# Transposing attention probabilities by DMA instead of on TensorE

### What is the reference?

```python
def _L1_xattn_ref(latents, context, Wq, Wk, Wv, Wo):
    N_HEADS, HEAD_DIM, N_KV_HEADS, N_GROUPS = 32, 128, 4, 8
    hidden_states = jnp.concatenate([context, latents], axis=1)
    q = (latents @ Wq).reshape(b, q_len, N_KV_HEADS, N_GROUPS, HEAD_DIM)
    k = (hidden_states @ Wk).reshape(b, kv_len, N_KV_HEADS, HEAD_DIM)
    v = (hidden_states @ Wv).reshape(b, kv_len, N_KV_HEADS, HEAD_DIM)
    scores = jnp.einsum('bqhgd,bkhd->bhgqk', q, k) * scale
    attn = jax.nn.softmax(scores.astype(jnp.float32), axis=-1)
    out = jnp.einsum('bhgqk,bkhd->bqhgd', attn, v)
    return out.reshape(b, q_len, N_HEADS * HEAD_DIM) @ Wo
```

### What was edited?

VectorE's row maximum is negated by GpSimd. GpSimd no longer scales the whole row of probabilities: ScalarE writes the fp16 hi half in rows, with the scale folded in, and VectorE the lo half. GpSimd copies the 32 tail columns of hi twice behind lo, so the second tensor has 640 columns (512 of lo, 32 tail columns of lo, twice 32 of hi, 32 zeros). SP transposes both tensors by DMA into the buffers that PV reads. PV of a pair runs at the end of the next pair's first item. PSUM bank 4, which held the transposes, becomes a third bank for the filler, the filler's portions are handed out by another rule, and the loads of SP are placed between the transposes by item.

```diff
-    return 0 if n == 0 else min((13 * n + 6) // 4, STEPS)
+    pairs = 13 * (n // 2 + n % 2) // 2
+    return 0 if n == 0 else min(pairs - 4 * (n % 2) + 3, STEPS)
...
-            return 5 + index % 2
+            return 4 + index % 3
...
+            def transposes(n):
+                p, r = n // 2, n % 2
+                cols = slice(r * P, (r + 1) * P)
+                sp.wait_ge(p_lo, n + 1)
+                sp.wait_ge(p_dup, n + 1)
+                if p >= 2:
+                    sp.wait_ge(pv_ready, p - 1)
+                sp.dma_start_transpose(pT_hi[p % 2][:, :, cols], p_half[r][:, 0:CTX]).then_inc(pT_in[n % 4], 16)
+                sp.dma_start_transpose(pT_lo[p % 2][:, :, cols], p_rest[r]).then_inc(pT_in[n % 4], 16)
+            sp.wait_ge(pad_ready, 2)
+            transposes(0)
+            for n in range(B * NITEM - 1):
+                transposes(n + 1)
+                if n in CONTEXT_AT:
+                    load_context(CONTEXT_AT[n])
+                if n in VALUES_AT:
+                    load_values(VALUES_AT[n])
+                if n in LOAD_PANEL_AT:
+                    c = LOAD_PANEL_AT[n]
...
+                    load_panel(c)
...
-                    pool.tensor_scalar(prob[u], prob[u], rinv[:, u:u + 1], PS, ALU.mult, ALU.mult)\
-                        .then_inc(prob_ready, 1)
+            for n in range(B * NITEM):
+                if n + 2 < B * NITEM:
+                    minus_max(n + 2)
+                if n + 1 < B * NITEM:
+                    tail_twice(n + 1)
+                if n + 2 < B * NITEM:
+                    norm(n + 2)
...
+            def prob_hi(n):
+                r = n % 2
+                act.wait_ge(norm_ready, n + 1)
+                if n >= 2:
+                    wait_transposed(act, n - 2)
+                act.activation(p_half[r], prob[r], ACT.Identity, scale=rinv[:, r:r + 1]).then_inc(p_hi, 1)
...
-                act.wait_ge(pt_ready, n + 1)
-                act.activation(pT_hi[g % 2][:, 0:CT, cols], ps[:, 4].rearrange("p (c q) -> p c q", c=CT), ACT.Copy)\
-                   .then_inc(pt_hi, 1)
-                act.wait_ge(pt_tail_ready, n + 1)
-                for part in (0, 2):
-                    ins = act.activation(pT_hi[g % 2][part * S:(part + 1) * S, CT, cols],
-                                         ps[0:S, 7, 256 + r * P:256 + (r + 1) * P], ACT.Copy)
...
+            def prob_lo(n):
+                r = n % 2
+                dve.wait_ge(p_hi, n + 1)
+                dve.scalar_tensor_tensor(p_rest[r][:, 0:KVL], prob[r], rinv[:, r:r + 1], p_half[r], ALU.mult,
+                                         ALU.subtract).then_inc(p_lo, 1)
...
-                dve.tensor_tensor(pT_lo[g % 2][:, 0:CT, cols], ps[:, 4].rearrange("p (c q) -> p c q", c=CT),
-                                  pT_hi[g % 2][:, 0:CT, cols], ALU.subtract)
...
-                for c in range(CT):
-                    last = pe.transpose(ps[:, 4, c * P:(c + 1) * P], prob[r][:, c * P:(c + 1) * P], ident)
-                last.then_inc(pt_ready, 1)
...
-                pe.transpose(ps[0:S, 7, 256 + r * P:256 + (r + 1) * P], prob[r][:, CTX:KVL], ident)\
-                  .then_inc(pt_tail_ready, 1)
...
+            def item(n):
+                score_ahead(n)
...
+                if n and n % 2 == 0:
+                    weigh_values(n // 2 - 1)
```

More of the change, by code:

```diff
@@ L82 @@
             **{10 * (b - RING) - 4 + 2 * k: (CSEQ[b], k, k + 1) for b in range(RING + 1, B) for k in range(4)}}
+CONTEXT_AT = {4: 5, 13: 6, 23: 7}
+VALUES_AT = {9: 3, 17: 4, 25: 5, 33: 6, 41: 7}
+LOAD_PANEL_AT = {5: 0, 34: 1, 40: 3, 43: 2, 48: 4, 54: 5, 56: 6, 58: 7}
 PANEL_AT = dict(enumerate((33, 35, 37, 39, 41, 43, 45, 47, 50, 51, 52, 53, 53, 54, 54, 55,
@@ L153, in program @@
         rinv = at(13.84375, 2)
+        rinv_one = at(14.65625, 2)
         gx = at(14.25, NT * NE + NT)
@@ L230, in program @@
         split_lo = [at(108 + 8 * i, KT, 512, dtype=F16) for i in range(2)]
-        pT_hi = [at(120 + 4.75 * i, CT + 1, 2 * P, dtype=F16) for i in range(2)]
-        pT_lo = [at(122.5 + 4.75 * i, CT, 2 * P, dtype=F16) for i in range(2)]
+        pT_hi = [at(120 + 4.75 * i, CT, 2 * P, dtype=F16) for i in range(2)]
+        pT_lo = [at(122 + 4.75 * i, CT + 1, 2 * P, dtype=F16) for i in range(2)]
         prob = [at(129.75 + 2.25 * i, KVL) for i in range(2)]
+        p_half = [at(kb, KVL, dtype=F16) for kb in (203, 204.0625)]
+        p_rest = [at(kb, CTX + P, dtype=F16) for kb in (205.125, 14.75)]
         k_hi = [at(134.5 + 17.5 * i, NKV, KVL, dtype=F16) for i in range(RING)]
@@ L355, in program @@
         inv_ready = sem("inv_ready")
-        norm_turn = sem("norm_turn")
-        prob_ready = sem("prob_ready")
+        norm_ready = sem("norm_ready")
+        pad_ready = sem("pad_ready")
+        p_hi = sem("p_hi")
+        p_lo = sem("p_lo")
+        p_dup = sem("p_dup")
+        pT_in = [sem(f"pT_in{i}") for i in range(4)]
         wv0_in = sem("wv0_in")
@@ L368, in program @@
         vb_in = [sem(f"vb_in{i}") for i in range(RING)]
[L369 to L373, removed]
         pv_ready = sem("pv_ready")
@@ L418, in filled @@
         def filled(n):
-            ended = [s for s in range(first_step(n - 1) + 2 if n else 0, first_step(n) + 2) if s % 4 == 3 and s < HSTEP0]
+            ended = [s for s in steps_of(n - 1) if s % 4 == 3 and s < HSTEP0] if n else []
             return ended[0] // 4 if ended else None
@@ L433, in fill_bank, with query_bank, unit_bank, wait_transposed @@
         def fill_bank(index):
-            return 5 + index % 2
+            return 4 + index % 3
+        def query_bank(half):
+            return fill_bank(half)
+        def unit_bank(u):
+            return fill_bank(u - EARLY + LATE_Q)
+        def wait_transposed(engine, n):
+            engine.wait_ge(pT_in[n % 4], 32 * (n // 4 + 1))
         def panel_chunks(n):
@@ L518, in load_panel @@
                 load(land[(c + 2) % 3], wo_v[:, c], land_in[(c + 2) % 3])
[L520 to L535, removed]
+            def transposes(n):
[17 more added lines that the diff above has]
+                    c = LOAD_PANEL_AT[n]
+                    if c == 0:
+                        sp.wait_ge(qp_ready, 2 * NPANEL)
+                    elif c < 3:
+                        sp.wait_ge(lo_done, KT * (CSEQ[5 + c] + 1))
+                    load_panel(c)
+            sp.wait_ge(sc_ready, B * NITEM)
+            sp.wait_ge(pv_ready, (B - 1) * NKV)
+            load(fg, dram["ffn_gate"].rearrange("(t p) n -> p t n", p=P), w5_in[1])
+            wait_transposed(sp, B * NITEM - 2)
+            wait_transposed(sp, B * NITEM - 1)
             for i, name in enumerate(("up_w", "gate_w")):
@@ L540, in _ @@
             sp.wait_ge(pv_ready, B * NKV)
-            sp.wait_ge(panel_split, KT * NPANEL)
-            load(fg, dram["ffn_gate"].rearrange("(t p) n -> p t n", p=P), w5_in[1])
             load(fu, dram["ffn_up"].rearrange("(t p) n -> p t n", p=P), w5_in[2])
@@ L632, in _, with minus_max, norm, tail_twice @@
             rsqrt(3)
[L633 to L636, removed]
-                    pool.tensor_scalar(prob[u], prob[u], rinv[:, u:u + 1], PS, ALU.mult, ALU.mult)\
-                        .then_inc(prob_ready, 1)
+            def minus_max(n):
+                r = n % 2
+                pool.wait_ge(rmax_done, n + 1)
+                pool.tensor_scalar(nmax[:, r:r + 1], rmax[:, r:r + 1], -(HD ** -0.5) / QS ** 2, None, ALU.mult)\
+                    .then_inc(max_ready, 1)
+            def norm(n):
+                r = n % 2
+                pool.wait_ge(inv_ready, n + 1)
+                pool.tensor_scalar(rinv[:, r:r + 1], rinv_one[:, r:r + 1], PS, None, ALU.mult).then_inc(norm_ready, 1)
+            def tail_twice(n):
+                r = n % 2
+                pool.wait_ge(p_hi, n + 1)
+                pool.tensor_copy(p_rest[r][:, KVL:KVL + 2 * S].rearrange("p (a s) -> p a s", a=2),
+                                 p_half[r][:, CTX:KVL].unsqueeze(1).to_broadcast([P, 2, S])).then_inc(p_dup, 1)
+            pool.wait_ge(pair_ready, 6)
+            for r in range(2):
+                pool.memset(p_rest[r][:, KVL + 2 * S:CTX + P], 0.0).then_inc(pad_ready, 1)
+            for n in range(2):
+                minus_max(n)
+            for n in range(2):
+                norm(n)
+            tail_twice(0)
+            for n in range(B * NITEM):
[5 more added lines that the diff above has]
+                    norm(n + 2)
             rsqrt(4, [0])
@@ L898, in exp_of @@
                 act.wait_ge(max_ready, n + 1)
+                if n >= 2:
+                    act.wait_ge(p_lo, n - 1)
                 act.activation(prob[r], psf[:, r * 1024:r * 1024 + KVL], ACT.Exp,
@@ L901, in exp_of, with output_hi @@
                                accum_out=esum[:, r:r + 1]).then_inc(exp_done, 1)
+            def prob_hi(n):
+                r = n % 2
+                act.wait_ge(norm_ready, n + 1)
+                if n >= 2:
```

(142 more changed lines are left out.)

### What does the profiler show before the change?

One profiled execution on the slowest core, in us unless ns is written; L12 is line 12 of the kernel. 1 busy time (PEld: TensorE's weight loads), 2 busy tenths in 40 slices (PEclk: granted clock), 3 DMA queues, 4 the chain that ended last, 5 costly groups with the idle time before them and its releaser, 6 DMA issues.

```text
span 588.0 us, 11458 instructions
## 1 busy us (share of the span) xinstructions
PE 554.9 (94%) x4584; PEld 353.0 (60%) x4584; DVE 409.6 (70%) x863; ACT 342.5 (58%) x719; POOL 127.9 (22%) x158
## 2 busy tenths in 40 slices
PE   5879889989988998999999999999999999999997
PEld 4338654555535787856665666665666565488543
DVE  4666886786856378767667767787768886596234
ACT  3863865554535456766666666777667885615200
POOL 1420320566560000111111111111112221400000
PEclk9989989999989999999999999999999999999999
DMA  7998020020020265122020200200420333682000
GB/s 273 387 390 290 30 74 1 3 73 2 3 71 11 81 189 173 72 73 78 2 79 1 75 4 8 72 1 3 148 73 9 136 108 100 285 304 89 0 1 36
DMA packets 28211, 55.98 MB, mean 95 GB/s; under 512 B 2080, under 2 KB 5408, under 8 KB 28032
## 3 DMA queue, kind: packets, MB, share of 16 engines
q1 hardware_dynamic: 27584, 55.26, 27.2%
q10 hardware_dynamic: 576, 0.01, 0.1%
HBM read 53.95 MB, written 0.52 MB: 93 GB/s over the span
## 4 chain that ended last, share of the span: by engine, by line
PE 74%; DVE 12%; ACT 4%; DMA 4%; issue 2%; POOL 1%; SPq 1%; POOLq 0%; DVEq 0%
PE ps L1512 19%; PE ps L1514 19%; PE ps L1513 19%; PE ps L1821 4%; PE ps L1687 3%; DVE mem L1237 3%; DMA mem<-in_ctx 3%; DVE mem L1050 2%; PE ps L1914 2%; DMA mem<-in_wk 1%; SPq L447 1%; PE ps L1826 1%; PE ps L1663 1%; PE ps L1562 1%; PE ps L1933 1%
## 5 line engine op out<-in xcount | busy, mean ns | idle before, releaser
L1512 PE MATMUL ps<-mem 128*128 128x512 f16 (+4 forms) x880 | 276.8, 317 | 7.4 <-DVE mem L1243 2.2
L1513 PE MATMUL ps<-mem 128*128 128x512 f16 (+4 forms) x880 | 276.6, 316 | 0.0
L1514 PE MATMUL ps<-mem 128*128 128x512 f16 (+4 forms) x880 | 269.5, 316 | 0.0
L1512 PEld LDWEIGHTS ps<-mem 128*128 128x128 f16 (+1 forms) x880 | 86.2, 98 | 61.7 <-issue 9.0
L1514 PEld LDWEIGHTS ps<-mem 128*128 128x128 f16 (+1 forms) x880 | 86.2, 98 | 55.8 <-issue 0.8
L1513 PEld LDWEIGHTS ps<-mem 128*128 128x128 f16 (+1 forms) x880 | 86.3, 98 | 51.1 <-issue 1.7
L637 POOL TENSOR_SCALAR mem<-mem 128x544 f32<-128x544 f32 x64 | 48.7, 762 | 256.1 <-DVE mem L1320 256.0
L899 ACT ACTIVATE mem<-ps,mem 128x544 f32<-128x544 f32 x64 | 45.6, 712 | 29.2 <-DVE mem L1315 27.9
L679 ACT ACTIVATE mem<-ps 128x512 f16<-128x512 f32 x64 | 38.1, 596 | 32.3 <-PE ps L1514 30.6
L1050 DVE SCALAR_TENSOR_TENSOR mem<-mem 128x512 f16<-128x512 f32 x72 | 52.1, 764 | 2.1 <-ACT mem L671 2.1
L1341 DVE TENSOR_TENSOR mem<-ps,mem 128x512 f16<-128x512 f32 x64 | 44.2, 691 | 12.2 <-ACT mem L922 11.3
(11 more groups left out here) (175 smaller groups left out, 662.9 us busy)
## 6 DMA issues: line engine op xcount, KB each, us to landing
mem<-in_wo SPq DMA_DIRECT2D x9, 1024.0 KB, 5.3
mem<-in_ctxT SPq DMA_DIRECT2D x8, 1024.0 KB, 6.2
mem<-in_wq SPq DMA_DIRECT2D x8, 1024.0 KB, 5.4
mem<-in_ctx SPq DMA_DIRECT2D x7, 1024.0 KB, 14.9
mem<-in_ffn_gate SPq DMA_DIRECT2D x1, 2496.0 KB, 8.9
mem<-in_ffn_up SPq DMA_DIRECT2D x1, 2496.0 KB, 14.5
mem<-in_ffn_down SPq DMA_DIRECT2D x1, 2304.0 KB, 9.3
mem<-in_wq SPq DMA_DIRECT2D x1, 2048.0 KB, 15.9
```

The costliest lines, as they stand in the source:

```text
L1512: pe.matmul(dst, l_hi, r_hi, start=first, stop=False)
L1513: pe.matmul(dst, l_hi, r_lo, start=False, stop=False)
L1514: return pe.matmul(dst, l_lo, r_hi, start=False, stop=last)
```

### How long did it take before?

| | before |
|---|---|
| median of 3 runs | 589.93 us |
| the profiled execution | 589.78 us |
| its span in the profile | 588.0 us |
| TensorE (PE) busy | 554.9 us, 94% |
| VectorE (DVE) busy | 409.6 us, 70% |
| ScalarE (ACT) busy | 342.5 us, 58% |
| GpSimd (POOL) busy | 127.9 us, 22% |
| DMA queue of the loads, share of 16 engines | 27.2% |
| chain that ended last, TensorE's share | 74% |

### What was predicted before the run?

The prediction took TensorE to bound the stage, at 4.04 us an item falling to 3.17. Saving 56 us less 13 us for waits, start and end gave 43, minus a few: about 550 us, range 536 to 612.

### Did it help?

Run time went down by 3.9%.

| | before | after |
|---|---|---|
| median | 590.07 us | 566.89 us |
| ratio, 95% interval | | 0.9607, 0.9532 to 0.9682 |
| the profiled execution | 589.78 us | 565.91 us |
| its span in the profile | 588.0 us | 563.7 us |

The change made the kernel faster by 23.2 us, 3.9%. In the changed kernel a three-matmul product is at L1588 to L1590, the row maximum at L1386, the hi half of the probabilities at L972, the lo half at L1403, the split of the output weights at L1421, the transposing DMAs at L546 and L547.

What follows compares the result with a forecast made beforehand.

Steps and rivals of the forecast that it cites:

- Direction and mechanism: Last attention: faster, chance 0.66, because fp32 transposes leave TensorE, busy for all 50.00 of 50 us.
- The step that missed: TensorE, last attention: transposes leaving save 0.60 us plus 0.27 us an item, 0.87 us together, 56 us over 64 items.
- The allowance for waits: Last attention: 13 us taken off the 56 us saving for waits, start and end, then minus a few.
- ScalarE and VectorE would not take over: Last attention: from 2.84 and 3.08 us an item both fall to some 2.4 to 2.8 us, under TensorE's 3.17.
- the DMAs fit into an item: SP's queue: two DMAs an item, about 295 KB, 1.5 us plus 1.8 us latency, fit into 3.17 us.
- sixteen large loads: SP's queue: sixteen large loads share it, each holding a transpose back by up to 5.3 us, mostly within the slack.
- The way to the other side: SP's queue: transposing DMAs at three times plain time, some 5 us an item, set the pace, 650 us; slower: 0.28.
- PV one pair late gives the DMAs their slack: Last attention: later PV leaves the chain from probabilities to PV about two items of slack.

### Why was the prediction near, and which step missed?

The prediction was 550 us, with 536 to 612 us as its range; the kernel took 566.9 us, and the kernel before 590.1. Direction and mechanism held; the size was too large by 17 of 40 us. In what follows an item is one of the 64 blocks of 128 rows of the last attention, and PV is the product of a pair of items with the values.

- Main cause of the outcome: the fp32 transposes left TensorE, which was full. They had held it for 0.55 us an item. Done twice in the kernel before, they cost 35.9 us more. Put back as idle work into the changed kernel, beside its DMAs, they raised it from 566.9 to 594.1 us.
- The step that missed: I added up busy times, 0.60 us for the four block transposes and 0.27 us for the tail, and took 0.87 us an item, 56 us in all, off TensorE. From start to start they held it for 0.44 and 0.11 us, so 35 us was all that could be had. This term was too large by 21 us, more than the whole miss. The Trainium skill's page Perfetto Trace Analysis (its opening note) calls matmul busy time a bad metric because matmuls are pipelined; the trace agrees, with 0.87 us an item by busy time and 0.55 us by starts.
- The allowance for waits, 13 us and a few more, some 16 in all, was too large by about 6 us, and this was luck: it hid part of the 21 us. In the stretch from 225 us to the end of the last attention (500 us in the changed kernel, 525 before) TensorE's waits grew from 4.0 to 12.4 us, and the granted clock, 0.93 instead of 1.00 over 26 us, cost another 1.8 us. 35 less these is 24.8 us, an estimate; the profiled span fell by 24.3 us.
- That ScalarE and VectorE would not take over held: between 400 and 450 us they were busy for 34.88 and 38.77 of 50 us, beside 49.15 us of TensorE.
- That the DMAs fit into an item held, but not by the sum given for it. I reckoned 1.5 us of transfer and 1.8 us of latency, which make 3.3 us, more than the 3.17 us that I had left for an item, and the time that issuing takes on SP's queue was not in it. In the trace the two DMAs of an item hold that queue for 2.5 of 3.67 us, and the first lands after 2.4 us as the median and after up to 7.1 us behind a 1 MB load. I also counted sixteen large loads on the queue; the trace has twelve of 1 MB between 232 and 491 us. Cutting each DMA to its first block saved 5.7 us.
- The way to the other side, DMAs at three times the plain time that set the pace, did not come. By the shares of the DMA queue they ran at about half the plain rate, an estimate (164 beside 345 GB/s). With the transposes put back as idle work the kernel slowed by 27.2 us, so TensorE and not the DMAs set the pace.
- That PV one pair late gives the DMAs their slack held, and is no side matter: with PV at the end of its own pair TensorE waited 44.8 us for DMAs, and the kernel took 608.3 us.
- What the prediction did not see: taking the transposes away without anything in their place, in the order of the kernel before, gives only 573.2 us. TensorE then waits 31 times for VectorE's split of PV's output into its two fp16 halves, time that the transposes had filled. The change moves that wait behind the filler, and TensorE's waits in the changed kernel show none for it. Moving it ahead of the next PV in that reduced kernel, with the tail splits on a constant in SBUF, gave 562.9 us.

### What carries over to other kernels?

Price work that leaves a full TensorE by the distance from its first start to the start of the next matmul, not by the busy time of its group; doubling the work in place measures the price directly. Then ask what the work was covering: a wait that it hid appears when it goes, so see whether the wait can stand behind other work. When a transfer by DMA replaces work on an engine, give its consumer the time of a landing beside the largest load on the queue (here up to 7.1 us), not of a landing alone (2.4 us).

### What did the runs show of the hardware?

A 128x128 fp32 transpose on TensorE has a duration of 272 ns and, within a stream of matmuls, gives way to the next after 0.11 us at the full clock. The Trainium skill's page TensorE: Matmul & The Clock Gate (Part 4: PE-mode transpose) has about 275 ns for one of 128x128 in bf16 in a kernel's context, which the duration of the fp32 ones here matches. The price in the stream was 0.56 us for five, four of 128x128 and one of 128x32, by the run that did each transpose twice in the kernel before (35.9 us more over 64 items).

A transposing DMA's cost on SP's queue hardly follows its size. The source view of the first of the two (128x512 in the changed kernel) in the run that cut each to its first 128x128 block:

```profile
L547 SPq DMA_TRANSPOSE mem<-mem x64: 1093/1095/2159, 235.1 to 460.2; - x64
...
DMA to landing us min/median/max: 2.2/2.3/6.3
```

A quarter of the data still took 1.10 instead of 1.19 us to issue and 2.3 instead of 2.4 us to land. Nor do the data move at the plain rate. The queue's line on the page of the changed kernel, and of the kernel before (packets, MB, share of 16 engines over the span):

```profile
q1 hardware_dynamic: 105408, 74.15, 48.8%
```
```profile
q1 hardware_dynamic: 27584, 55.26, 27.2%
```

The loads, 55.26 MB, took 27.2% of 588.0 us, 160 us of all engines, which is 345 GB/s. The transposes added 18.89 MB and 115 us (48.8% of 563.7 us, less 160), so they ran at 164 GB/s, an estimate that gives the loads the same 160 us in both kernels. They also added 77,824 packets, which is 243 bytes each; whether this is what makes them slow, no run shows. The Trainium skill's page Advanced Engine Details and Errata (section X-Bar Transpose (TRN2)) has transposing DMAs as fast as regular ones; for these from SBUF to SBUF the measurement differs, at about half the rate, and it decides.
